# Token lists of a mixture-of-experts stage rebuilt with the tiles innermost

## The chip, the cores and the metric

One core of a Trainium2 chip runs the whole kernel in one launch. The time is that of the device in microseconds. It is given for single runs and as the median of several; the profile is that of one further execution. PE is the matmul engine (TensorE), PEld its weight loads, DVE the vector engine, ACT the scalar engine, POOL the GpSimd engine, SP the engine that only issues transfers.

## What is computed

Four residual blocks over 8192 tokens of 128 channels: a state-space block, a dense choice among 8 experts, attention, and last the block that the change is in. In it 48 experts each choose their own 256 tokens (the expert's best logits), run them through four small two-layer networks, weigh the result by a softmax over the chosen logits and add it to the tokens' rows:

```
cap = int(CAP_FACTOR * T / E)            # 256
logits = xf @ Wr.T                       # T = 8192 tokens, E = 48
vals, idx = jax.lax.top_k(logits.T, cap)
w = jax.nn.softmax(vals, axis=-1)
xg = xf[idx]
h = jax.nn.gelu(jnp.einsum('ecd,esdm->ecsm', xg, W1) + b1[:, None], approximate=False)
y = jnp.einsum('ecsm,esmk->ecsk', h, W2) + b2[:, None]
y = y.reshape(E, cap, D) * w[..., None]
out = jnp.zeros_like(xf).at[idx.reshape(-1)].add(y.reshape(-1, D))
```

## The kernel before

The last block is the function `chosen_experts`. Tokens lie as 64 tiles (`NTILE`) of 128 partitions. A search by halving (32 steps of `mark`, `add_up` and `narrow`) finds for each expert the cut above which 256 logits lie. Then the token numbers have to be written one behind the other into `slot_token`, two columns of 128 numbers per expert. That is done for eight experts at a time: a list q, of six lists in all.

A list is made in these steps. `test` (DVE) marks the chosen tokens, `chain` (DVE) selects them into `kept` and counts them along the tiles, `rank` (PE, five matmuls) adds the counts over partitions, and `digits` (DVE) turns a token's rank into its place, `slot`, and that into two digits of 16. `heat` (DVE) compares both digits with the constants 0 to 15 (`code`), giving the one-hot tensors `hot_a` and `hot_b` of 64 tiles x 16 x 8; `code_part` (ACT) multiplies `hot_b` by the partition number and `with_tile` (DVE) by the tile number, into `coded`. `invert` (PE) runs one matmul for each tile, with `hot_a` as weights and 256 columns of `coded`, and sums the 64 in one bank: there stand, for each place, the partition number and the tile number of its token. `collect` (DVE) joins them to a token number, `put` (PE, 16 matmuls with the constant `place`) brings them into the right partitions, and `tokens` (DVE) writes them out as integers.

The loop over the experts is written out by hand on every engine. POOL issues `add(e)`, the two indirect scatters with addition that write expert e (L1636), and behind it `gather(e + 4)`, the two indirect gathers of a later expert's rows (L1626). `add(e)` waits for `result(e)` of DVE and for the landing of the scatters of expert e - 1; a gather waits for its list (`slotted`) once in eight experts. PE runs for each expert `up` four times, `down`, `turn` (transposes of the gathered rows of the next expert) and `turn_back`; `turn_back(e - 1)` stands in the loop of expert e, behind `turn(e + 1)`. ACT runs `gelu`, `turn_out` and `y_out`. SP loads the experts' weights.

List 0 is made before the loop with nothing beside it, list 1 partly before it and partly beside experts 0 to 4, and each later list q beside experts 8q - 16 to 8q - 5: `steps(e)` gives the step k from 0 to 11 at which list q is in expert e. Before the change: `test` at k = 0, `chain` 1, `rank` and `digits` 3, the parts of `heat` 4 to 6, `code_part` 6 and 8, `invert` in halves of 32 matmuls at 7 and 9, `collect` 9, `put` and `tokens` 11. `place` is also the home of an earlier stage's tensor, so it has to keep its size.

## Time and profile before

| | |
|---|---|
| median of 3 runs | 3850.3 us (3845.7 to 3851.6) |
| profiled execution | 3841.5 us, span 3839.7 us |
| busy share PE / PEld / DVE / ACT / POOL | 86 / 61 / 71 / 58 / 72% |
| instructions | 68246 |
| mean granted clock of PE | 0.95 of 2.4 GHz |

The busy shares are means over four blocks with different limits; the change touches only the last of them, the last 530 us of the span. Times in the rows are microseconds from the start of the span. A row of the timeline has the start, the duration, engine, line, operation, output <- inputs, shape and count, and in brackets the idle time ahead of it and what ended it. A row of the windows has, for a stretch, its length and then each engine's busy time and number of instructions (PE, PEld, DVE, ACT, POOL), the granted clock as a share of 2.4 GHz, the share of DMA engines busy and the GB/s.

### The profile page before, as it was taken

Reading aid. Unit: us, or ns where it says so; the run is one execution under the profiler, and the core shown is the slowest. Engines: PE = TensorE matmul, PEld = TensorE weight load, DVE = VectorE, ACT = ScalarE, POOL = GpSimd, SP = SyncE. Lnnn points to the kernel's source line nnn. Section 1 sums busy time; section 2 is a strip of 40 time slices with the busy share of each in tenths; the row PEclk is TensorE's granted clock in tenths of the full one; section 3 lists DMA queues with packets and bytes.
Section 4 is the critical chain, followed back from the end, with each engine's and each line's share of the span. In section 5 each row is a group of like instructions: output and inputs, shape, how many; then the busy total and the mean of one; then the engine's idle time right before and its main releaser. Section 6 shows DMA issues by size and latency. Waiting matters only on the chain. (4 is left out here: it accounts for less than half of the span.)

```text
span 3839.7 us, 68246 instructions
## 1 busy us (share of the span) xinstructions
PE 3315.4 (86%) x25436; PEld 2328.6 (61%) x25505; DVE 2723.0 (71%) x4099; ACT 2215.3 (58%) x4247; POOL 2782.1 (72%) x1790
## 2 busy tenths in 40 slices
PE   3777887887787899999999999999999999547776
PEld 1333443343343687887777877887788777435553
DVE  4888888888886467666776667666766676785541
ACT  5778887887884455555555555555555555104443
POOL 3776777677675588878887888878887888107886
PEclk8899999999998899999999999999999999877887
DMA  4000000100000000000000000000000000103443
GB/s 124 28 28 33 28 27 22 39 27 22 33 28 6 17 7 2 7 7 7 2 7 7 7 4 4 7 7 7 2 7 7 7 2 7 37 2 65 85 86 71
DMA packets 75448, 88.60 MB, mean 23 GB/s; under 512 B 17696, under 2 KB 56224, under 8 KB 75040
## 3 DMA queue, kind: packets, MB, share of 16 engines
q1 hardware_dynamic: 56736, 69.82, 5.9%
q0 software_dynamic: 18432, 14.95, 2.6%
q8 instruction: 188, 3.08, 0.3%
q14 instruction: 92, 0.75, 0.1%
HBM read 68.23 MB, written 16.52 MB: 22 GB/s over the span
## 5 line engine op out<-in xcount | busy, mean ns | idle before, releaser
L1040 POOL TENSOR_SCALAR b_probs<-b_probs,b_inv 128x512 f32<-128x512 f32 x1024 | 1584.4, 1566 | 366.0 <-DVE b_inv L1197 364.2
L1076 ACT ACTIVATE b_probs<-b_s_ps,b_neg_max 128x512 f32<-128x512 f32 x1024 | 695.4, 694 | 648.8 <-DVE b_neg_max L1192 648.8
L341 POOL TENSOR_TENSOR choice_place<-a_h,a_c_row 128x1024 f32<-128x1024 f32 x256 | 545.8, 2137 | 254.8 <-DVE a_h L684 246.1
L1192 DVE TENSOR_REDUCE b_neg_max<-b_s_ps 128x2 f32<-128x1024 f32 x512 | 601.7, 1216 | 67.4 <-PE b_s_ps L1354 67.3
L684 DVE TENSOR_TENSOR_SCAN a_h<-key_home,a_drive 128x1024 f32<-128x1024 f32 x256 | 585.5, 2287 | 33.7 <-ACT key_home L483 1.2
L780 PE MATMUL a_y_ps<-choice_place,a_ident_f 128*128 128x512 f32 x1024 | 525.4, 638 | 69.4 <-POOL choice_place L341 45.1
L1366 PE MATMUL b_pt_ps<-attention_ident,b_probs 128*128 128x128 f32 x4096 | 558.6, 279 | 13.9 <-POOL b_probs L1040 11.8
L1366 PEld LDWEIGHTS b_pt_ps<-attention_ident,b_probs 128*128 128x128 f32 x4096 | 438.4, 141 | 147.2 <-issue 98.5
L1354 PE MATMUL b_s_ps<-b_k_t,b_q_t 64*128 64x256 f32 x4096 | 512.7, 390 | 2.0 <-ACT b_probs L1076 2.0
L1378 PEld LDWEIGHTS b_o_ps<-b_probs_t,b_v 128*64 128x64 f32 x8192 | 441.9, 137 | 114.9 <-ACT b_probs_t L1083 72.8
L1378 PE MATMUL b_o_ps<-b_probs_t,b_v 128*64 128x128 f32 x8192 | 503.8, 276 | 0.0
L1202 DVE COPY b_probs_t<-b_pt_ps 128x512 f32<-128x512 f32 x512 | 350.8, 685 | 167.6 <-PE b_pt_ps L1366 163.7
L1083 ACT ACTIVATE b_probs_t<-b_pt_ps 128x512 f32<-128x512 f32 x512 | 304.4, 595 | 281.7 <-PE b_pt_ps L1366 278.2
L1354 PEld LDWEIGHTS b_s_ps<-b_k_t,b_q_t 64*128 64x128 f32 x4096 | 375.2, 187 | 149.6 <-issue 86.4
L780 PEld LDWEIGHTS a_y_ps<-choice_place,a_ident_f 128*128 128x128 f32 x1024 | 189.9, 198 | 245.3 <-issue 147.7
L679 DVE TENSOR_TENSOR a_drive<-a_du,a_b_ps 128x1024 f32<-128x1024 f32 x256 | 313.4, 1224 | 24.2 <-POOL a_du L329 4.4
L1197 DVE RECIPROCAL b_inv<-b_sums 128x2 f32<-128x2 f32 x512 | 86.0, 170 | 237.0 <-ACT b_probs L1076 236.8
L1626 POOL DMA_INDIRECT c_xg<-token_rows,c_slot_token x96 | 118.4, 1233 | 170.8 <-DVE c_slot_token L1915 141.8
L1636 POOL DMA_INDIRECT out<-c_yw,c_slot_token x96 | 174.7, 1820 | 56.4 <-issue 25.6
L1076 ACT ACTIVATION_READ_ACCUMULATOR b_probs<-b_s_ps,b_neg_max 128x1 f32 x1024 | 215.4, 210 | 0.0
L773 PE MATMUL a_b_ps<-a_proj,a_pick_b 128*128 128x512 bf16 x240 | 96.0, 400 | 136.9 <-DVE a_drive L679 135.1
L482 ACT ACTIVATE key_home<-a_delta,a_a_neg 128x512 f32<-128x512 bf16 x256 | 183.4, 716 | 29.5 <-DVE a_h L684 23.3
(230 smaller groups left out, 4728.4 us busy)
## 6 DMA issues: line engine op xcount, KB each, us to landing
a_c_row<-a_c_rows SPq DMA_DIRECT2D x64, 512.0 KB, 3.8
c_w<-in_e_w SPq DMA_DIRECT2D x48, 256.0 KB, 2.6
out<-x_all SPq DMA_DIRECT2D x16, 256.0 KB, 2.3
token_rows<-b_xl SPq DMA_DIRECT2D x16, 256.0 KB, 2.3
c_w<-in_e_w SPq DMA_DIRECT2D x48, 64.0 KB, 2.8
token_rows<-x_all SPq DMA_DIRECT2D x1, 1536.0 KB, 11.5
c_xg<-token_rows,c_slot_token POOLq DMA_INDIRECT x96, 2.7
out<-c_yw,c_slot_token POOLq DMA_INDIRECT x96
```

Source lines behind the costliest of these rows:

```text
L341: pool.tensor_tensor(hc[:, n % 2, :, :], h[:, n % 4, :, :], c_row[:, n, :].unsqueeze(1).to_broadcast([P, 2, SEQ]), ALU.mult).then_inc(hc_m ...
L679: dve.tensor_tensor(drive[:, :, :], du[:, par, :, :], b_ps[:, :].unsqueeze(1).to_broadcast([P, 2, SEQ]), ALU.mult).then_inc(drove, 1)
L684: dve.tensor_tensor_scan(h[:, n % 4, :, :].rearrange("p a b -> p (a b)"), decay[:, n % 4, :, :].rearrange("p a b -> p (a b)"), drive[:, :, ...
L780: ins = pe.matmul(y_ps[:, k, :], ident_f[:, :], hc[:, n % 2, k, :], start=n == 0, stop=n == NST - 1)
L1040: pool.tensor_scalar(probs[:, g % 4, h, :], probs[:, g % 4, h, :], inv[:, g % 4, h:h + 1], None, ALU.mult).then_inc(evened, 1)
L1076: ins = act.activation(probs[:, g % 4, h, :], s_ps[:, g % 2, h, :], ACT.Exp, bias=neg_max[:, g % 2, h:h + 1], accum_out=sums[:, g % 2, h:h ...
L1083: act.activation(probs_t[:, g % 4, 0, :, :], pt_ps[:, 0, :, :], ACT.Copy).then_inc(turn_out_act, 1)
L1192: dve.tensor_reduce(neg_max[:, g % 2, :], s_ps[:, g % 2, :, :], AX.X, ALU.max, negate=True).then_inc(maxed, 1)
L1202: dve.tensor_copy(probs_t[:, g % 4, 1, :, :], pt_ps[:, 1, :, :]).then_inc(turn_out_dve, 1)
L1354: ins = pe.matmul(s_ps[:, g % 2, h, cols], q_t[own_rows, j % 2, t * P:(t + 1) * P], k_t[own_rows, j % 2, cols], start=half == 0, stop=half ...
L1366: ins = pe.transpose(pt_ps[:, h, kt, :], probs[:, g % 4, h, kt * P:(kt + 1) * P], ident[:, :])
L1378: ins = pe.matmul(o_ps[h * DH:(h + 1) * DH, t * P:(t + 1) * P], v[:, j % 2, kt, h * DH:(h + 1) * DH], probs_t[:, g % 4, h, kt, :], start=k ...
```

## The change

The tiles become the innermost dimension of every tensor of a list: `hot_a` and `hot_b` are now 16 x 8 x 64 tiles, `coded` 2 x 16 x 8 x 64. A comparison with one constant is one DVE instruction over 512 contiguous elements (`hot_low`, `hot_high`, 16 each), with no `code`, no casts and 16-bit digits. The weights and the columns of each matmul of `invert` are then read with a step of 64 elements, 128 bytes. `invert`, `code_part` and `with_tile` come in quarters of 16 tiles, at k = 7 to 10, 5 to 8 and 6 and 7 (two each). `tile_full` and the ACT instruction that filled it go. `collect` no longer joins the two numbers, `put` moves both in bf16, and `tokens` joins them. `rank(q)` moves ahead of `up(e, 2)` on PE; `rank(1)` goes behind `turn(0)`, and `chain(1)` waits until gather 0 is issued. `digits` comes at k = 2. Gather 8 moves behind `add(5)`. The Gelu table is loaded by a small instruction before the loop.

```
-        slot = sb("slot", [P, NTILE, 8], I32)
-        digit = sb("digit", [P, 2, NTILE, 8], I32)
...
-        hot_a = sb("hot_a", [P, NTILE, 16, 8], BF16)
+        slot = sb("slot", [P, 8, NTILE], I16)
+        digit = sb("digit", [P, 2, 8, NTILE], I16)
+        hot_a = sb("hot_a", [P, 16, 8, NTILE], BF16)
+        hot_b = sb("hot_b", [P, 16, 8, NTILE], BF16)
+        spread = sb("spread", [P, 16, 2, 2, 8], BF16)
...
+            def ahead(e):
+
+                if e == LEAD:
+                    return ()
+                if e == LEAD + 1:
+                    return 2 * LEAD, 2 * LEAD + 1
+                return (e + LEAD,) if e + LEAD < NE1 else ()
...
+            gather(0)
+            pool.sem_inc(first_sent, 1)
...
-            code_part(0, 0)
-            code_part(0, 1)
+            for k in range(4):
+                code_part(0, k)
+            act.activation(warm[:, :], part[:, :], ACT.Gelu)
...
-                for t in range(hf * HT, (hf + 1) * HT):
-                    ins = pe.matmul(o_ps[:, 0:256], hot_a[:, t, :, :].rearrange("p a e -> p (a e)"),
-                                    coded[:, t, :, :].rearrange("p a e -> p (a e)"),
+                for t in range(k * QT, (k + 1) * QT):
+                    ins = pe.matmul(o_ps[:, 0:256], hot_a[:, :, :, t].rearrange("p a e -> p (a e)"),
+                                    coded[:, :, :, :, t].rearrange("p c b e -> p (c b e)"),
                                     start=t == 0, stop=t == NTILE - 1)
...
-                dve.tensor_single_scalar(digit[:, 0, :, :], slot[:, :, :], 4, ALU.arith_shift_right)
+                dve.tensor_single_scalar(digit[:, 0, :, :], slot[:, :, :], -16, ALU.bitwise_and)
                 own(dve.tensor_single_scalar(digit[:, 1, :, :], slot[:, :, :], 15, ALU.bitwise_and))
-                dve.tensor_copy(slot_a[:, :, :], digit[:, 0, :, :])
-                own(dve.tensor_copy(slot_b[:, :, :], digit[:, 1, :, :]))
...
+            def hot_low(q):
+                wait(dve, inverted, 4 * q)
+                for b in range(16):
+                    ins = dve.tensor_scalar(hot_b[:, b, :, :], digit[:, 1, :, :], float(b), None, ALU.is_equal)
+                own(ins)
+                dve.sem_inc(hots, 1)
+
+            def hot_high(q, k):
+
+                for b in range(4 * k, 4 * k + 4):
+                    ins = dve.tensor_scalar(hot_a[:, b, :, :], digit[:, 0, :, :], float(16 * b), None, ALU.is_equal)
+                ins.then_inc(highs, 1)
...
             def collect(q):
-                dve.wait_ge(inverted, 2 * q + 2)
-                own(dve.tensor_copy(token[:, :, :], o_ps[:, 0:128].rearrange("p (b e) -> p b e", e=8)))
...
+                dve.wait_ge(inverted, 4 * q + 4)
                 wait(dve, placed, q)
...
+                for n in range(2):
+                    ins = dve.tensor_tensor(spread[:, :, n, :, :], o_ps[:, n * 128:(n + 1) * 128].rearrange(
+                        "p (b e) -> p b e", e=8).unsqueeze(2).to_broadcast([P, 16, 2, 8]),
+                        e_mask[:, :, :].unsqueeze(1).to_broadcast([P, 16, 2, 8]), ALU.mult)
```

On PE and DVE the order around the loop becomes:

```
             put(0)
+            turn(0)
             rank(1)
-            turn(0)
...
                 turn(e + 1) if e + 1 < NE1 else None
+                for q, k in steps(e):
+                    rank(q) if k == 3 else None
+                put(1) if e == 5 else None
                 up(e, 2)
...
             collect(0)
             tokens(0)
+            dve.wait_ge(first_sent, 1)
+            chain(1)
             digits(1)
-            heat(1, 0)
+            hot_low(1)
+            for k in range(2):
+                hot_high(1, k)
             for e in range(NE1):
+                collect(1) if e == 4 else None
+                tokens(1) if e == 5 else None
                 result(e)
```

## Rows read from the trace of the kernel before

**Rows 1.** Windows: five stretches of the last stage.

```profile
3413.90:3452.90 39.00, 16.91 (x103) 12.82 (x106) 30.90 (x34) 7.42 (x2) 0.02 (x1) 0.65 0.00 1
3452.90:3470.20 17.30, 10.36 (x39) 5.20 (x37) 9.61 (x12) 9.75 (x14) 10.80 (x8) 0.70 0.21 61
3470.20:3546.70 76.50, 56.89 (x331) 40.27 (x333) 41.05 (x57) 31.07 (x51) 55.59 (x33) 0.77 0.34 66
3546.70:3784.60 237.90, 189.51 (x1139) 131.55 (x1140) 101.48 (x173) 105.14 (x201) 193.39 (x128) 0.82 0.43 87
3784.60:3839.70 55.10, 27.36 (x144) 16.85 (x144) 6.28 (x21) 14.65 (x33) 33.30 (x24) 0.74 0.32 52
```

**Rows 2.** Waits from 3440 us on: total, times, longest.

```profile
POOL c_xg L1626 <- DVE c_slot_token L1915: 141.8, 1, 141.8
...
PE c_t_ps L1745 <- DMA c_xg<-token_rows,c_slot_token: 69.7, 26, 7.4
```

**Rows 3.** Timeline of list 0 and the start of the experts.

```profile
3412.24 0.85 PE L1703 MATMUL c_h_ps<-c_coded,choice_ones_b 128*128 128x96 bf16 x16 [0.73 <-DVE c_coded L1824]
...
3421.13 0.63 PE L1715 MATMUL c_r_ps<-c_run,choice_ones_b 128*128 128x512 bf16 x1
...
3421.56 0.63 PE L1717 MATMUL c_r_ps<-c_run,choice_ones_b 128*128 128x512 bf16 x1
...
3422.72 1.22 DVE L1869 SCALAR_TENSOR_TENSOR c_order<-c_r_ps,c_kept 128x1024 f32<-128x1024 f32 x1 [0.69 <-PE c_r_ps L1719]
...
3431.42 3.71 ACT L1656 ACTIVATE c_coded<-c_hot_b,choice_part 128x4096 bf16<-128x4096 bf16 x1 [110.62 <-DVEq L1890]
...
3435.19 5.51 PE L1729 MATMUL c_o_ps<-c_coded,c_hot_a 128*128 128x256 bf16 x32 [12.57 <-ACT c_coded L1656]
...
3442.03 3.67 PE L1729 MATMUL c_o_ps<-c_coded,c_hot_a 128*128 128x256 bf16 x32 [1.33 <-ACT c_coded L1656]
...
3446.86 4.87 PE L1737 MATMUL c_o_ps<-c_spread,choice_place 128*128 128x16 f32 x32 [1.17 <-DVE c_spread L1909]
...
3452.88 1.23 POOL L1626 DMA_INDIRECT c_xg<-token_rows,c_slot_token  x1 [141.85 <-DVE c_slot_token L1915]
...
3458.14 1.28 ACT L1667 ACT_TABLE_LOAD   x1
```

**Rows 4.** Groups by form, from 3440 us on: busy us, mean ns.

```profile
L1880 DVE TENSOR_TENSOR c_hot_b<-c_slot_b,choice_code 128x4096 bf16<-128x4096 bf16 x10 | 22.8, 2284 | 0.0
...
L1872 DVE SCALAR_TENSOR_TENSOR c_slot<-c_order 128x512 int32<-128x512 f32 x5 | 6.2, 1249 | 0.2
...
L1874 DVE TENSOR_SCALAR c_digit<-c_slot 128x512 int32<-128x512 int32 x5 | 2.1, 427 | 0.2
```

**Rows 5.** Groups by form, DVE in the search (3355 to 3414).

```profile
L1842 DVE TENSOR_SCALAR c_coded<-c_coded 128x1536 uint16<-128x1536 bf16 x2 | 1.1, 560 | 0.1
```

**Rows 6.** Timeline: POOL and DVE at single instructions.

```profile
3694.09 1.72 POOL L1636 DMA_INDIRECT out<-c_yw,c_slot_token  x1 [0.30 <-issue]
...
3694.39 0.43 DVE L1874 TENSOR_SCALAR c_digit<-c_slot 128x512 int32<-128x512 int32 x1
...
3697.44 2.61 POOL L1626 DMA_INDIRECT c_xg<-token_rows,c_slot_token  x1 [0.31 <-issue]
...
3783.30 0.97 POOL L1626 DMA_INDIRECT c_xg<-token_rows,c_slot_token  x1 [0.30 <-issue]
...
3784.62 1.62 POOL L1636 DMA_INDIRECT out<-c_yw,c_slot_token  x1 [0.35 <-issue]
...
3789.56 0.73 DVE L1924 TENSOR_SCALAR c_yw<-c_back_ps,c_xg,c_inv 128x128 f32<-128x128 f32 x2
...
3816.23 1.56 POOL L1636 DMA_INDIRECT out<-c_yw,c_slot_token  x1 [2.45 <-DMA out<-c_yw,c_slot_token]
```

**Rows 7.** Windows: two stretches of eight experts.

```profile
3608.00:3670.75 62.75, 48.72 (x295) 33.83 (x294) 31.46 (x50) 27.60 (x50) 51.33 (x32) 0.80 0.42 83
...
3731.48:3784.62 53.14, 44.31 (x264) 29.55 (x262) 8.17 (x28) 22.45 (x51) 41.52 (x32) 0.83 0.48 97
```

More of the change, by code:

```diff
@@ L1601, in steps, with quarter @@
             return [(q, e - (8 * q - 16)) for q in range(2, NPLACE) if 0 <= e - (8 * q - 16) < 12]
-        def half(hf):
-            return slice(hf * HT, (hf + 1) * HT)
+        def quarter(k):
+            return slice(k * QT, (k + 1) * QT)
         @block.sync
@@ L1643, in _ @@
             pool.wait_ge(rows_done, 16)
-            for e in range(LEAD):
+            gather(0)
+            pool.sem_inc(first_sent, 1)
+            for e in range(1, LEAD):
                 gather(e)
@@ L1647, in _ @@
                 add(e)
-                if e + LEAD < NE1:
-                    gather(e + LEAD)
+                for n in ahead(e):
+                    gather(n)
             pool.wait_ge(added, 32 * NE1)
@@ L1653, in _, with code_part @@
         def _(act):
-            def code_part(q, hf):
-                act.wait_ge(hots, 2 * q + hf + 1)
-                act.activation(coded[:, half(hf), 0, :], hot_b[:, half(hf), :, :].rearrange("p t a e -> p t (a e)"),
-                               ACT.Copy, scale=part[:, 0:1]).then_inc(coded_s, 1)
+            def code_part(q, k):
+                act.wait_ge(hots, q + 1)
+                act.activation(coded[:, 0, :, :, quarter(k)], hot_b[:, :, :, quarter(k)], ACT.Copy,
+                               scale=part[:, 0:1]).then_inc(coded_s, 1)
             def turn_out(e):
@@ L1784, in _ @@
             rank(0)
-            invert(0, 0)
-            invert(0, 1)
+            for k in range(4):
+                invert(0, k)
             put(0)
+            turn(0)
             rank(1)
-            turn(0)
             for e in range(NE1):
@@ L1797, in _ @@
                 up(e, 3)
-                invert(1, 0) if e == 1 else None
-                invert(1, 1) if e == 3 else None
-                put(1) if e == 4 else None
                 for q, k in steps(e):
-                    rank(q) if k == 3 else None
-                    invert(q, 0) if k == 7 else None
-                    invert(q, 1) if k == 9 else None
+                    invert(q, k - 7) if 7 <= k < 11 else None
                     put(q) if k == 11 else None
+                for k in range(4):
+                    invert(1, k) if e == min(k + 2, 4) else None
             down(NE1 - 1)
@@ L1952, in _ @@
             digits(0)
-            dve.wait_ge(filled, 1)
-            for k in range(3):
-                heat(0, k)
-            chain(1)
+            hot_low(0)
+            for k in range(4):
+                hot_high(0, k)
+            for k in range(4):
+                with_tile(0, k)
+            keep(1)
             collect(0)
             tokens(0)
+            dve.wait_ge(first_sent, 1)
+            chain(1)
             digits(1)
-            heat(1, 0)
+            hot_low(1)
+            for k in range(2):
+                hot_high(1, k)
             for e in range(NE1):
+                collect(1) if e == 4 else None
+                tokens(1) if e == 5 else None
                 result(e)
-                heat(1, 1) if e == 0 else None
-                heat(1, 2) if e == 1 else None
-                collect(1) if e == 3 else None
-                tokens(1) if e == 4 else None
+                if e == 0:
+                    hot_high(1, 2)
+                    hot_high(1, 3)
+                    with_tile(1, 0)
+                if e == 1:
+                    for k in range(1, 4):
+                        with_tile(1, k)
                 for q, k in steps(e):
-                    test(q) if k == 0 else None
+                    if k == 0:
+                        test(q)
+                        keep(q)
                     chain(q) if k == 1 else None
-                    digits(q) if k == 3 else None
-                    heat(q, k - 4) if 4 <= k <= 6 else None
-                    collect(q) if k == 9 else None
+                    digits(q) if k == 2 else None
+                    hot_low(q) if k == 3 else None
+                    if 4 <= k < 6:
+                        hot_high(q, 2 * k - 8)
+                        hot_high(q, 2 * k - 7)
+                    if 6 <= k < 8:
+                        with_tile(q, 2 * k - 12)
+                        with_tile(q, 2 * k - 11)
+                    collect(q) if k == 10 else None
                     tokens(q) if k == 11 else None
```

98 lines of the change are left out of this document (39 added, 59 removed).

## The prediction

> **What bounds the kernel now.** I read the time by stretches first, then the waits, then the timeline of the last stage. The change touches only that last stage, the choice of tokens and the 48 experts, which begins near 3310 us. Of it I cut five stretches [rows 1]: the lists of the first eight experts (3413.9 to 3452.9), the start of expert 0 (to 3470.2, the first row scatter), experts 0 to 7 (76.5 us), 8 to 39 (237.9 us), and the end (55.1 us). The reader is to see that two different things set the time.
>
> In the first stretch POOL does nothing. Its first gather waits 141.8 us for the first list [rows 2], and everything up to it is one chain through DVE, ACT and PE. Whatever shortens that chain comes off the end.
>
> Later POOL sets the pace. An undisturbed scatter instruction takes 1.62 us and a gather about 1.0 us with some 0.30 us between them [rows 6], so an expert costs 2 x 1.6 + 2 x 1.0 + 4 x 0.3 = 6.4 us, and eight cost 51.3 us. The eight experts from 3731.5 take 53.14 us, with 41.52 us of POOL busy; the eight from 3608.0, where DVE also builds a list, take 62.75 us, with 51.33 us busy for the same 32 instructions [rows 7]. So 9.8 us of the 11.4 us over the floor is POOL's own instructions becoming longer under DVE's work. One of them: the gather at 3697.44 takes 2.61 us, while the scatter at 3694.09, under DVE's digit instructions, takes 1.72 us [rows 6]. I compared each long POOL instruction with the DVE instructions above it: two-input bf16 ones cost POOL about 0.6 us per us, the one-input digit ones about 0.1 us per us. PE waits 69.7 us for gathered rows in this stage [rows 2], so PE has room beside POOL, though little at any one expert.
>
> **The first list, step by step.** Up to 3422.72, when `order` starts, nothing changes.
> Digits. `slot` reads 512 f32 with a stride and takes 1249 ns [rows 4], as long as `order` needs for 1024 in order, 1.22 us [rows 3]. Read in order it should take some 0.70 us. The two casts (0.34 us start to start, from rows of the form of `digit`) go; the digits on 16 bits take 0.3 instead of 0.43 us [rows 4]. `digits` ends at 3425.3 instead of 3426.8.
> Comparisons. 32 one-input instructions of 512 elements replace four two-input ones of 4096 at 2284 ns. The nearest row is the one-input instruction on 16 bits in the search, 1536 elements in 560 ns [rows 5]; short ones take near 0.18 us, so 512 take 0.3 us, and 0.22 us start to start, as neighbours overlap by some 0.09 us. Bounds: 0.19 us (a third of 560 ns), and 0.34 us if they only reach the rate of `digit`. I take 0.22: 16 make 3.5 us, 32 make 7.0 us against 8.8 us (bounds 6.1 and 10.9).
> ACT's product by `part` starts when all 16 of the low digit are done, 3428.9, instead of 3431.42 [rows 3]. Four quarters of 2048 elements cost 1.9 us each by 3.71 us for 4096 [rows 3], some 7.4 us together: done at 3436.3. DVE meanwhile makes the high digit (to 3432.4) and four tile products, half as long as the 2284 ns ones (to 3437.0).
> TensorE. 64 matmuls of 256 columns. At 1.2 GHz one takes 213 ns, at 2.4 GHz 107 ns; the first 32 took 5.51 us and the last 32 3.67 us [rows 3]. They can begin at 3433.6. If the stride costs nothing, 17 matmuls at 1.2 GHz and 47 at 2.4 GHz end at 3442.3, against 3445.70.
> What the stride costs no row shows. Floor: nothing, 107 ns. Ceiling: DVE's strided read in `slot`, (1249 - 160) / 512 = 2.1 ns per element, hence 540 ns for 256 columns. Between them lies the ratio of that row, half rate, 213 ns. I take the floor by the nearest row of PE itself: the matmul of L1715 jumps by 128 bytes eight times in its 512 columns and takes 0.63 us like its packed neighbour of L1717 [rows 3]. Eight jumps are few; this is my weakest step.
> After that: `collect` is two instructions from PSUM, 0.8 us instead of 1.1. `put` becomes 16 bf16 matmuls of 32 columns; the search's 16 of 96 columns take 0.85 us [rows 3] against 4.87 us for the f32 ones [rows 3], a gain of 3.9 us. `tokens` gains an instruction, +0.2 us. The first gather then starts at 3445.5 instead of 3452.88: **-7.4 us**.
>
> **From there to the first scatter.** `turn(0)` now stands ahead of `rank(1)` on PE, and `chain(1)` waits until gather 0 is issued. Before, `rank(1)` ran while PE waited for rows; now it ends at about 3452.6 and the first `up` starts after it, some 2 us later than it could. The Gelu table, 1.28 us at 3458.14 [rows 3], is loaded early (+0.5 us gained on the path). No 3.7 us ACT part stands between experts 0 and 1 any more, which brings `y_out(0)` forward by about 2.9 us. But DVE now has `digits(1)`, `hot_low(1)` and two quarters of the high digit ahead of `result(0)`, until about 3460.9. So the first scatter is at 3462.0 instead of 3470.2: **-8.2 us** in all, cumulative with the 7.4.
>
> **Experts 0 to 7** took 76.5 us, 25 over the floor. The pieces of list 1 are spread: PE's are 16 matmuls instead of 32, ACT's 1.9 us instead of 3.7. PE should no longer make POOL wait. There remain: POOL lengthened by DVE, some 10 us, and the moved gather. Gather 8 goes behind scatter 5: scatter 5 follows scatter 4 directly and waits for its landing, as at the end, where 2.45 us of idling show [rows 6]. Then `turn(8)` comes late for `result(6)`: from the end of a gather (3784.27) to the end of the `result` behind its `turn` (3790.3) pass 6.0 us [rows 6], of which gather 9 covers 2.6. Together +5 us for a move that costs nothing where its cover, PE running ahead, holds. 51.3 + 10 + 5 + 1 = 67 us: **-9.4 us**.
>
> **Experts 8 to 39.** Per list, DVE's two-input work falls: the comparisons' 8.8 us, which cost POOL 5.3 us, become 7.0 us of one-input work that costs 0.7 us if it behaves as the digits do, and `slot` (which also lengthened POOL) halves. I count 7 us of lengthening instead of 9.8, since the smaller pieces also meet POOL's instructions oftener. `rank(q)` now stands between `turn` and `turn_back`, on the short path from gathered rows to the next scatter, with some 1 us per list. Four stretches of eight go from 238.0 to about 228.6 us: **-9.4 us**. Quarters of 16 matmuls (1.7 us, or 3.4 us at 1.2 GHz) fit into PE's waits. The last experts and the 8 us behind POOL's last instruction stay. The 7.0 us copy that filled `tile_full` lay under the search, and one small load fewer lies at the start: nothing.
>
> **The sum:** -8.2 - 9.4 - 9.4 = **-27.0 us**. Against the profiled execution (3841.5 us, span 3839.7) it is 3814.5; that execution ran 8.8 us under the median of the runs, so the forecast of the median is 3850.3 - 27.0 = **3823 us**. Its own range is 3812 to 3836: the moved gather at twice its cost or at none, and comparisons at 0.19 to 0.34 us.
>
> **The rivals.**
> *Strided reading at half rate.* A matmul takes 213 ns at least. List 0 is 5.3 us later, each quarter takes 3.4 us or more beside 44.31 / 8 = 5.5 us of PE per expert [rows 7], in a POOL step of 62.75 / 8 = 7.8 us, about 1 us too much for four experts of each list. With 5 us for list 0, 4 for list 1 and 13 for the other four, -27 + 22 = -5 us: **3845 us**. For it: `slot`'s row. Against it: it is another engine's row.
> The Trainium skill's "SBUF — State Buffer", section "Door 1: The DMA port swizzle", says that lines in SBUF are 16 bytes long and that an access that goes to a new line each time pays a penalty; here each column is 128 bytes from the last. By that rule the time is this rival's rather than mine, and DVE's row agrees with it (half rate).
> *Slower: PE pays per element what DVE pays.* At 540 ns, 64 matmuls take 34.6 us. List 0 comes 26 us later than forecast; in each later list the quarters (8.6 us) and 5.5 us of expert outrun POOL's 7.8 us by 6 us four times over, 24 us for each of five lists: -27 + 26 + 120 = +119 us, **3969 us**. It decides from about 250 ns per matmul on. Against it: PE has kept its pace with every operand in the trace.
> *The comparisons block POOL as the old ones did.* At 0.6 us per us the 7.0 us cost 4.2 us per list instead of 0.7, over five lists 18 us back: **3841 us**. For it: most of the long POOL instructions lie under comparisons. Against it: 1.54 us of one-input instructions from 3694.39 lengthened the 1.6 us of one POOL instruction by 0.12 us [rows 6].
> The Trainium skill's "SBUF — State Buffer", section "Who interferes with whom", has DVE instructions in a two-port mode lock GpSimd out until they end. By that rule this rival's time would be right; the scatter at 3694.09 doesn't agree, though such short locks may hide between POOL's own accesses.
>
> **How the numbers follow.** Forecast 0.45; half rate 0.25; blocking 0.12; per-element price 0.08; other mishaps, such as DVE's `result` queued behind 16 comparisons or the moved gather costing twice, 0.10. The first three hold 0.82, from 3812 up to the half-rate case's own upper end, some 3856: the range is 3811 to 3857. Within 0.2% (7.7 us), about what a measurement of this kernel can tell from no change, is 3842.6 to 3858. Faster: 0.45, two fifths of half rate, half of blocking, and a little of the rest: 0.63. Same: half of half rate, half of blocking, some of the rest: 0.21. Slower: 0.16.
>
> **What would show it.** The matmuls of `invert`, 107 ns apart at 2.4 GHz, or 213, or 540. The comparisons 0.22 us apart. The first gather 7 us nearer to the end of the search, the first scatter 8 us. `put` under 1.5 us. The POOL instructions under comparisons, 1.6 and 1.0 us. A longer pause ahead of the scatter of expert 6. PE's idle time ahead of `turn` down by no more than the strided matmuls add. If the matmuls are longer than 213 ns the prediction is wrong whatever else holds; if they are 107 ns and POOL is still lengthened by 9 us per list, the third step is.

## The result and the profile after

| | before | after |
|---|---|---|
| median of the runs | 3848.5 us (3845.7 to 3851.6, 4 runs) | 3927.2 us (3921.0 to 3927.9, 4 runs) |
| ratio to before, 95% interval | | 1.0201 (1.0183 to 1.0218) |
| profiled execution, span | 3841.5, 3839.7 us | 3921.0, 3919.2 us |

The changed kernel is 79 us slower by the medians, 2.0%. The forecast was 27 us faster with a range of 3811 to 3857: the time lies outside it, on the other side.

The same five stretches as [rows 1], from the trace after (columns as there): up to the first gather, to the first scatter, to scatter 8, to scatter 40, the end.

```profile
3410.70:3460.70 50.00, 30.64 (x85) 11.77 (x85) 24.77 (x60) 9.17 (x6) 0.00 (x0) 0.51 0.00 0
3460.70:3477.70 17.00, 11.23 (x55) 6.42 (x55) 10.99 (x35) 6.92 (x14) 8.77 (x8) 0.73 0.22 63
3477.70:3571.90 94.20, 80.98 (x298) 41.32 (x299) 34.25 (x89) 33.47 (x56) 47.12 (x32) 0.71 0.29 55
3571.90:3863.40 291.50, 251.72 (x1082) 136.29 (x1080) 93.04 (x259) 106.52 (x207) 180.96 (x128) 0.76 0.36 71
3863.40:3919.20 55.80, 26.12 (x144) 16.48 (x144) 6.27 (x21) 14.66 (x33) 33.39 (x24) 0.74 0.33 52
```

The first stretch is 11 us longer, experts 0 to 7 take 94.2 us against 76.5 and experts 8 to 39 take 291.5 against 237.9. The start of expert 0 and the end did not move. In the fourth stretch PE is busy 62 us more, POOL 12 us less: the bound has gone from POOL to PE. The timeline of list 0 shows where.

```profile
3419.53 1.23 DVE L1880 SCALAR_TENSOR_TENSOR c_order<-c_r_ps,c_kept 128x1024 f32<-128x1024 f32 x1 [0.70 <-PE c_r_ps L1726]
3420.79 0.69 DVE L1883 SCALAR_TENSOR_TENSOR c_slot<-c_order 128x512 int16<-128x512 f32 x1
...
3422.05 3.32 DVE L1891 TENSOR_SCALAR c_hot_b<-c_digit 128x512 bf16<-128x512 int16 x16
3425.46 7.68 ACT L1665 ACTIVATE c_coded<-c_hot_b,choice_part 128x2048 bf16<-128x2048 bf16 x4 [114.81 <-DVEq L1893]
...
3428.76 4.62 DVE L1902 TENSOR_TENSOR c_coded<-c_hot_b,choice_tile_no 128x2048 bf16<-128x2048 bf16 x4
3430.12 27.72 PE L1738 MATMUL c_o_ps<-c_coded,c_hot_a 128*128 128x256 bf16 x64 [10.70 <-DVE c_coded L1902]
...
3458.76 0.61 PE L1746 MATMUL c_o_ps<-c_spread,choice_place 128*128 128x32 bf16 x16 [0.92 <-DVE c_spread L1911]
...
3460.72 1.23 POOL L1625 DMA_INDIRECT c_xg<-token_rows,c_slot_token  x1 [152.92 <-DVE c_slot_token L1920]
```

All pieces but one have their forecast sizes. The 64 matmuls of `invert` take 27.72 us, 433 ns each, where 8.7 us were in the sum (before: 5.51 and 3.67 us for 32 each [rows 3]). The search also ended 3.2 us earlier in this execution than in the one of before; its end differs by up to 9 us between executions of kernels that don't touch it, so from here on stretches are compared and not clock readings. Two of the experts with a quarter of list 2, with what POOL waits for:

```profile
3622.38 7.08 PE L1738 MATMUL c_o_ps<-c_coded,c_hot_a 128*128 128x256 bf16 x16 [1.41 <-DVE c_coded L1902]
...
3634.38 0.17 DVE L1928 RECIPROCAL c_inv<-c_back_ps 128x1 f32<-128x1 f32 x1 [11.01 <-PE c_back_ps L1782]
...
3634.61 7.04 PE L1738 MATMUL c_o_ps<-c_coded,c_hot_a 128*128 128x256 bf16 x16
...
3635.59 2.34 POOL L1643 DMA_INDIRECT out<-c_yw,c_slot_token  x1 [6.08 <-DVE c_yw L1932]
```

A quarter takes 7.0 us, more than POOL's whole 6.4 us per expert. PE's own work on the expert comes behind it, so `turn_back` is late, `result` waits 11.01 us and the scatter 6.08. From expert 9 to 34 the steps from scatter to scatter are 10.8 to 13.4 us at the experts with a quarter and 6.4 to 7.7 at the others. The waits from 3440 us on sum it up:

```profile
POOL out L1643 <- DVE c_yw L1932: 118.2, 22, 15.2
...
DVE c_spread L1911 <- PE c_o_ps L1738: 22.5, 1, 22.5
```

Before, the first of these was 22.7 us in 10 times:

```profile
POOL out L1636 <- DVE c_yw L1924: 22.7, 10, 4.8
```

### The profile page after: what moved, and what is told of

Its sections match the earlier page's. It is cut to its first block and busy times, and to the rows that moved or that the text cites. A ratio compares the mean times of both kernels' runs of the same rounds, so it can differ in the third digit from the quotient of the medians.

```text
span 3919.2 us, 68318 instructions
## 1 busy us (share of the span) xinstructions
PE 3427.2 (87%) x25409; PEld 2332.2 (60%) x25409; DVE 2702.4 (69%) x4267; ACT 2211.0 (56%) x4259; POOL 2760.5 (70%) x1790
## 5 line engine op out<-in xcount | busy, mean ns | idle before, releaser
L678 DVE TENSOR_TENSOR a_drive<-a_du,a_b_ps 128x1024 f32<-128x1024 f32 x256 | 313.5, 1224 | 25.8 <-POOL a_du L328 4.4
L1643 POOL DMA_INDIRECT out<-c_yw,c_slot_token x96 | 166.8, 1737 | 150.8 <-DVE c_yw L1932 118.2
L1676 ACT ACTIVATE c_hid<-c_h_ps,choice_b 128x256 f32<-128x256 f32 x192 | 89.7, 474 | 256.1 <-PE c_h_ps L1763 255.6
L1625 POOL DMA_INDIRECT c_xg<-token_rows,c_slot_token x96 | 103.4, 1077 | 181.9 <-DVE c_slot_token L1920 152.9
```

Source lines behind the costliest of these rows:

```text
L678: dve.tensor_tensor(drive[:, :, :], du[:, par, :, :], b_ps[:, :].unsqueeze(1).to_broadcast([P, 2, SEQ]), ALU.mult).then_inc(drove, 1)
```

## The experiments

Each ratio is to the kernel before, run beside the variant. The next table gives the medians, and the stretches of one profiled execution of each by POOL's rows: from the start of `test(0)` (the end of the search) to the first gather, to the first scatter, to scatter 8, to scatter 40.

| kernel | median us | ratio, 95% | to gather 0 | to scatter 0 | to scatter 8 | to scatter 40 |
|---|---|---|---|---|---|---|
| before | 3848 to 3851 | 1 | 39.0 | 17.3 | 76.4 | 238.0 |
| after | 3927.2 | 1.0183 to 1.0218 | 50.0 | 17.0 | 94.3 | 291.4 |
| inner8 | 3950.5 | 1.0237 to 1.0271 | 51.7 | 17.0 | 98.1 | 306.6 |
| inner4 | 3830.7 | 0.9933 to 0.9966 | 37.1 | 16.9 | 76.9 | 224.6 |
| inner2 | 3821.5 | 0.9920 to 0.9947 | 32.5 | 17.0 | 72.4 | 228.4 |
| weights64 | 3817.5 | 0.9904 to 0.9932 | 32.7 | 17.0 | 72.2 | 226.0 |
| inner2_rank | 3823.4 | 0.9916 to 0.9944 | 32.4 | 17.0 | 75.7 | 222.6 |
| inner2_gather | 3814.4 | 0.9892 to 0.9922 | 32.4 | 17.0 | 65.6 | 225.2 |
| gather_rank | 3814.0 | 0.9883 to 0.9917 | 32.5 | 17.0 | 68.0 | 220.9 |
| put_only | 3835.2 | 0.9944 to 0.9972 | 34.5 | 18.5 | 71.9 | 235.6 |
| after_gather | 3920.6 | 1.0168 to 1.0198 | 50.0 | 17.0 | 87.2 | 291.5 |

The stretches are single executions: in experts 8 to 39 inner2 and weights64, whose orders are the same, differ by 2.4 us. Differences of that size say nothing by themselves.

**The stride by itself.** A kernel of its own: groups of 64 matmuls, with about 13 us of idle time ahead of each, whose operands are read with a step. It computes nothing of the reference and was executed once.

```
cols(t, n, step) = t[:, 0:n * step].rearrange("p (n s) -> p n s", s=step)[:, :, 0]
pe.matmul(ps[:, 0:256], cols(a, 128, 1), cols(a, 256, step), ...)   # 64 times; step 1, 2, 4, 8, 16, 64
```

> A kernel of its own with nothing of the reference in it (its output is the input x copied): 20 groups of 64 matmuls on PE, each group on its own line, with about 13 us of idling ahead of each group. The moving operand (256 columns) or the weights (128) are read with steps of 1 to 64 elements. 
The timeline of PE. L49 to L69: moving operand of 256 bf16 columns at steps of 1, 2, 4, 8, 16, 64 elements. L73 to L81: stationary operand at 4, 8, 64. L85: both at 64. L93 to L105: 32 moving columns, stationary operand at 1, 4, 8, 64.

```profile
22.25 9.88 PE L49 MATMUL ps<-a 128*128 128x256 bf16 x64 [22.25 <-DVE f L38]
45.12 8.92 PE L53 MATMUL ps<-a 128*128 128x256 bf16 x64 [12.98 <-DVE pad L43]
67.03 14.67 PE L57 MATMUL ps<-a 128*128 128x256 bf16 x64 [12.98 <-DVE pad L43]
94.68 29.07 PE L61 MATMUL ps<-a 128*128 128x256 bf16 x64 [12.98 <-DVE pad L43]
136.74 29.60 PE L65 MATMUL ps<-a 128*128 128x256 bf16 x64 [12.99 <-DVE pad L43]
179.32 27.75 PE L69 MATMUL ps<-a 128*128 128x256 bf16 x64 [12.98 <-DVE pad L43]
220.06 9.97 PE L73 MATMUL ps<-a 128*128 128x256 bf16 x64 [12.98 <-DVE pad L43]
243.01 8.78 PE L77 MATMUL ps<-a 128*128 128x256 bf16 x64 [12.98 <-DVE pad L43]
264.77 9.84 PE L81 MATMUL ps<-a 128*128 128x256 bf16 x64 [12.98 <-DVE pad L43]
287.60 30.23 PE L85 MATMUL ps<-a 128*128 128x256 bf16 x64 [12.99 <-DVE pad L43]
...
373.32 1.89 PE L93 MATMUL ps<-a 128*128 128x32 bf16 x64 [12.98 <-DVE pad L43]
388.19 2.29 PE L97 MATMUL ps<-a 128*128 128x32 bf16 x64 [12.98 <-DVE pad L43]
403.47 4.17 PE L101 MATMUL ps<-a 128*128 128x32 bf16 x64 [12.98 <-DVE pad L43]
420.62 5.97 PE L105 MATMUL ps<-a 128*128 128x32 bf16 x64 [12.98 <-DVE pad L43]
```

It is nearly all the moving operand: with its columns 64 elements apart the group takes 27.75 us (434 ns a matmul), with the stationary ones 64 apart 9.84 us, like no stride. Both at 64 take 30.23 us, 2.5 more than the moving one alone; the changed kernel, which has both, shows 27.72. A step of 2 is free, 4 costs 229 ns a matmul, 8 and more 434 to 463. The steps fall together if 16 bytes are one unit: with four bf16 columns in 16 bytes nothing is lost, with two the time is 14.67 us, with one 28 to 30 us. So each 16 bytes that are touched cost 27.75 / 64 / 256 = 1.7 ns (14.67 / 64 / 128 = 1.8). The stationary operand's stride shows clearly only where the matmul above it is short: 32 columns, 1.89 to 5.97 us.

None of the three theories held in full. The first was right on step 64 and wrong on step 4 (107 ns expected, 229 found) and on the weights (215 ns expected, 9.84 / 64 = 154 found). One thing this kernel leaves mixed: the bf16 groups at steps 8, 16 and 64 ran at a granted clock of 0.50, those at 2 and 4 at 0.82. The changed kernel has the same matmuls at both levels. Two of its quarters, with the clock as the last number but two:

```profile
3622.38:3629.46 7.08, 7.08 (x17) 3.06 (x18) 0.99 (x1) 1.00 (x1) 5.86 (x5) 0.50 0.31 46
3658.33:3665.37 7.04, 7.04 (x18) 3.01 (x17) 2.98 (x4) 0.48 (x1) 4.88 (x3) 0.93 0.22 20
```

At 0.50 and at 0.93 the quarter takes the same time, so the price is the stride's and not the clock's.

**The changed kernel with 4 and 8 tiles innermost.** The layout of `coded`, `hot_a`, `hot_b` and `digit` is cut into blocks of TI tiles; the order of the work stays. The edit on `coded` and on the matmul:

```diff
-        coded = sb("coded", [P, 2, 16, 8, NTILE], BF16)
+        coded = sb("coded", [P, TB, 2, 16, 8, TI], BF16)      # TI = 4 or 8, TB = NTILE // TI
...
-                    ins = pe.matmul(o_ps[:, 0:256], hot_a[:, :, :, t], coded[:, :, :, :, t], ...)
+                    ins = pe.matmul(o_ps[:, 0:256], hot_a[:, t // TI, :, :, t % TI],
+                                    coded[:, t // TI, :, :, :, t % TI], ...)
```

> The changed kernel with four tiles innermost instead of 64: hot_a, hot_b and coded are 16 blocks x 16 x 8 x 4 tiles, the digit instructions read slot in that order. PE's columns are then 8 bytes apart, two in each 16 bytes. Comparisons, pieces and order of the work stay. Theory 1 (line rule): a matmul of invert takes 107 ns at 2.4 GHz (213 at 1.2 GHz), the first list's 64 matmuls some 9 us instead of 27.7, the scatters no longer wait 5 us in each expert with a quarter, and the kernel lands where the prediction put it, 3815 to 3830 us. Theory 2 (packing): the matmuls stay at 430 ns and the time at 3927. A rival that the spread pieces and the moved waits are what costs: the time stays above 3850 though the matmuls are fast.

> As the one with four, but eight tiles innermost: PE's columns are 16 bytes apart, each in a new 16 bytes. Theory 1 (line rule): 430 ns per matmul as with 128 bytes, and the time of the changed kernel, 3915 to 3930 us. A theory in which the distance itself costs (banks, or a fetch of 32 or 64 bytes): faster than 430 ns and a time between.

inner4 (8 bytes from column to column) is 0.5% faster than before, just outside the 3815 to 3830 us expected of it, and its matmuls are not at the 107 ns of its theory. inner8 (16 bytes) is slower than 64 innermost, where 3915 to 3930 us was expected. The list matmuls of list 0 in inner4, and a quarter further on:

```profile
3434.00 14.89 PE L1741 MATMUL c_o_ps<-c_coded,c_hot_a 128*128 128x256 bf16 x64 [10.70 <-DVE c_coded L1907]
```

```profile
3600.41 3.83 PE L1741 MATMUL c_o_ps<-c_coded,c_hot_a 128*128 128x256 bf16 x16
```

That is 233 and 239 ns a matmul, near the 229 of step 4. In inner8 a quarter takes 7.48 us where 64 innermost has 7.04; the kernel of strides has the same order, 29.07 us at step 8 and 27.75 at 64. Over 20 quarters and list 0 that is some 10 us of the 23 between them. Most of the rest is seen in PE's other matmuls. The stretch of experts 8 to 39, in inner8, inner4 and inner2:

```profile
3586.38:3892.98 306.60, 267.37 (x1083) 138.37 (x1081) 91.91 (x259) 106.47 (x208) 182.47 (x129) 0.69 0.35 67
3545.58:3770.16 224.58, 180.75 (x1079) 110.29 (x1077) 92.35 (x258) 105.94 (x207) 178.83 (x129) 0.92 0.47 92
3535.75:3764.18 228.43, 171.40 (x1049) 114.99 (x1045) 90.88 (x254) 103.56 (x203) 180.10 (x129) 0.83 0.47 90
```

PE is busy 15.6 us longer in inner8 than in the changed kernel (251.7), but the list matmuls give only 6.4 of it (104.7 against 98.3). The others ran at a lower granted clock, 0.69 against 0.76: `up` took 103.8 us instead of 98.4. Why the clock stands lower, and why 16 bytes are dearer than 128, stays open.

**Two innermost, and the stationary operand alone left as in the change.** The first is inner4's edit with TI = 2. The second:

```diff
-        hot_a = sb("hot_a", [P, TB, 16, 8, TI], BF16)
+        hot_a = sb("hot_a", [P, 16, 8, NTILE], BF16)
...
-                    ins = pe.matmul(o_ps[:, 0:256], hot_a[:, t // TI, :, :, t % TI], ...)
+                    ins = pe.matmul(o_ps[:, 0:256], hot_a[:, :, :, t], ...)
```

> The changed kernel with two tiles innermost instead of 64, so that a tile's column in the moving operand lies 4 bytes from the next: four columns per 16-byte line. Line theory (TensorE's moving operand costs 1.66 ns per 16-byte line that it touches, as the rows of pace have it at steps 4 to 64): 64 lines take 106 ns, so a list matmul takes its full pace of about 107 ns against 213 in inner4; the 64 matmuls of list 0 end 6.8 us earlier than in inner4, a quarter takes 1.7 us instead of 3.4 between the experts, and the median is 3820 to 3825 us. Rival (213 ns in inner4 is the price of any step over one): the median stays at that of inner4, 3831 us, and the list matmuls at 213 ns. Second rival (VectorE's comparisons write runs of 32 bytes and lose their pace of 0.21 us): matmuls at 107 ns, but the sixteen comparisons in a row take over 5 us, and the median is 3830 us or above.

> inner2 with the high digit's indicators (the stationary operand) alone back in the layout of the changed kernel, all 64 tiles innermost, 128 bytes between a tile's neighbouring columns; the moving operand stays two innermost. Moving-operand theory (a stride in the weights is loaded under the 256-column matmul before): list matmuls at 107 ns as in inner2, median within 2 us of inner2. Rival (weight loads with 128-byte steps cost in the kernel too, where 128 columns have to be read in 107 ns): 200 ns or more per matmul, median 3830 us or above.

List 0 in inner2, then in weights64:

```profile
3433.42 10.10 PE L1741 MATMUL c_o_ps<-c_coded,c_hot_a 128*128 128x256 bf16 x64 [10.86 <-DVE c_coded L1907]
```

```profile
3435.34 10.41 PE L1742 MATMUL c_o_ps<-c_coded,c_hot_a 128*128 128x256 bf16 x64 [10.78 <-DVE c_coded L1908]
```

With 4 bytes from column to column the matmuls are back at the pace of before (a quarter takes 2.00 us at a granted clock of 1.00 and 3.57 at 0.50; before, the last 32 of list 0 took 3.67 us at 1.00). The median is 3821.5 us: with the stride made harmless, the rest of the change is 27 us faster than before by the medians. The stationary operand at 128 bytes costs 0.10 us a quarter (2.10 us), and the median is 4.0 us lower, not higher, where it was expected within 2 us; the intervals overlap. Strided reading of the moving operand alone turned -27 into +79 us.

**The moved gather, and the moved rank.** Both orders were taken back, singly and together, and the gather also in the changed kernel. The gather's is the order of before. The rank's is not quite: `rank(q)` stands behind the fourth `up` again, but at k = 2 and not 3, as `digits` now comes at k = 2.

```diff
             def ahead(e):
-                if e == LEAD:
-                    return ()
-                if e == LEAD + 1:
-                    return 2 * LEAD, 2 * LEAD + 1
                 return (e + LEAD,) if e + LEAD < NE1 else ()
```

```diff
-                for q, k in steps(e):
-                    rank(q) if k == 3 else None
                 put(1) if e == 5 else None
                 up(e, 2)
...
                 for q, k in steps(e):
+                    rank(q) if k == 2 else None
                     invert(q, k - 7) if 7 <= k < 11 else None
```

> inner2 with the gather of expert 8 back where the kernel before has it, behind scatter 4 (each expert's scatter is followed by the gather four ahead). The prediction priced the move at +5 us on the steps of experts 4 to 6, with list 1 late. If that holds also with the list matmuls at their full pace, this kernel is 3 to 5 us faster than inner2, the steps 4 to 7 together shorter by that. Rival (the move lets scatter 5 go while list 1 is being finished, and something of equal length is saved at step 5): within 1 us of inner2. Rival on the other side: gather 8 waits for the tokens of list 1 and holds scatter 5 behind it: 2 to 5 us slower than inner2.

> inner2 with the rank matmuls of lists 2 to 5 back behind the fourth up step of the expert before, instead of between its second and third. The prediction priced the move at +1 us per list, +4 us in all, as 12 matmuls of 512 columns (about 2.9 us) then stand ahead of up 2 and 3 and the down of that expert. If so: 3 to 4 us faster than inner2. Rival (POOL is the pace of that step and TensorE has slack there): within 1 us of inner2. Rival: ranks one expert earlier, as here, make nothing late, but the test behind them on VectorE moves the end by under 1 us either way.

> inner2 with both orders undone: gather 8 behind scatter 4 again, and the rank matmuls behind the fourth up step again. If the rank's place costs nothing, as inner2_rank against inner2 has it (3823.4 against 3821.5), this stands within 2 us of inner2_gather (3814.4). If its cost was hidden behind the late list 1 in inner2, and comes out where that is gone, it is 3 us or more faster than inner2_gather, some 3811 us.

> The changed kernel as it is (64 tiles innermost, list matmuls at 433 ns), with the gather of expert 8 back behind scatter 4. In inner2 this took 7 us off. Theory (the price is scatter 5 going straight behind scatter 4 and gathers 8 and 9 both late for experts 8 and 9, whatever the list matmuls cost): 4 to 7 us faster than the changed kernel, some 3921 us. Rival (with two quarters of 7 us in a row at expert 4, list 1 is late itself, and gather 8 behind scatter 4 waits for it with scatter 5 behind): no faster than the changed kernel, or slower by up to 5 us.

The gather's move costs 7.1 us by the medians and 6.8 in the stretch of experts 0 to 7 (72.4 against 65.6); in the changed kernel 6.6 and 7.1. POOL in inner2 from scatter 4 to scatter 6:

```profile
3500.47 2.83 POOL L1645 DMA_INDIRECT out<-c_yw,c_slot_token  x1 [3.38 <-DVE c_yw L1937]
3503.61 1.58 POOL L1645 DMA_INDIRECT out<-c_yw,c_slot_token  x1 [0.30 <-issue]
3507.60 1.56 POOL L1645 DMA_INDIRECT out<-c_yw,c_slot_token  x1 [2.41 <-DMA out<-c_yw,c_slot_token]
...
3519.30 2.35 POOL L1645 DMA_INDIRECT out<-c_yw,c_slot_token  x1 [3.17 <-DVE c_yw L1937]
```

Scatter 5 waits 2.41 us for the landing of scatter 4, and scatter 6 waits 3.17 us for its result, both as the prediction had them. With the gather back, POOL has no wait over 0.30 us between scatters 4 and 6. Three pairs show the gain, the third being inner2_rank and gather_rank (75.7 and 68.0 us); it is above the 3 to 5 us expected of inner2_gather.

The rank's move saves nothing and costs nothing in the medians (3823.4 against 3821.5, and 3814.0 against 3814.4), where 3 to 4 us were expected. The stretches hint at two effects that cancel: put back, it gives 5.8 and 4.3 us in experts 8 to 39 and takes 3.3 and 2.4 us in experts 0 to 7. The first is not far above what single executions differ by: taking the gather back, which moves nothing behind expert 8, changed the same stretch by 3.2 and 1.7 us. In experts 0 to 7 the place behind the fourth `up` puts `rank(2)` beside the first quarter of list 1; that this is the reason is read from the order and was not tried by itself.

**The bf16 put alone**, in the kernel before: `place` and `spread` in bf16, the two parts of a token number in separate columns, joined behind.

```diff
-    ("place", [P, 16, P], F32, "place"),
+    ("place", [P, 2 * 16, P], BF16, "place"),
...
-        spread = sb("spread", [P, 16, 2, 8])
+        spread = sb("spread", [P, 16, 2, 2, 8], BF16)
...
-                    ins = pe.matmul(i_ps, place[:, b, :], spread[:, b, :, :].rearrange("p h e -> p (h e)"),
+                    ins = pe.matmul(o_ps[:, 256:288], place[:, b, :], spread[:, b, :, :, :].rearrange("p c h e -> p (c h e)"),
```

> The kernel before with one part of the change alone: the sixteen matmuls that put the collected slots in their places take bf16 operands (32 columns: the two digits of a token number apart) instead of f32 ones, and the two digits are joined behind them. Theory of the prediction: in list 0 the put falls from 4.87 us to 0.6 and the joining adds 0.2, the copies ahead of it lose some 0.3, so the first gather comes 4 us earlier, and the whole is 4 to 5 us faster than before, 3843 to 3845 us. Rival (the put is hidden in the other lists and its gain in list 0 is given back before the first scatter): within 1 us of before. Rival: in lists 1 to 5 the f32 put also kept TensorE for 5 us of an expert's 6.4, and the gain is 6 to 9 us.

The put and what follows it in list 0:

```profile
3446.67 0.57 PE L1738 MATMUL c_o_ps<-c_spread,choice_place 128*128 128x32 bf16 x16 [0.85 <-DVE c_spread L1908]
...
3448.58 1.23 POOL L1627 DMA_INDIRECT c_xg<-token_rows,c_slot_token  x1 [137.43 <-DVE c_slot_token L1917]
```

In list 0 it gains 4.4 us, as expected. By the medians it gains 15.6 us in all (interval 10.8 to 21.6), by the traces some 10: 3.3 at the first scatter, 4.5 in experts 0 to 7, 2.4 in 8 to 39. None of the three expectations reached 10. By the medians that is over half of the 27 us that inner2 gives, by the traces half of its 20 (6.8, 4.0 and 9.5).

**Comparisons and products done twice**, in inner2_gather, for lists 2 to 5; a second pass waits for the first.

```diff
-                for b in range(16):
+                for b in tuple(range(16)) * (2 if q > 1 else 1):
```

```diff
-                dve.tensor_tensor(coded[:, quarter(k), 1, :, :, :], hot_b[:, quarter(k), :, :, :], numbers, ALU.mult)
+                for n in range(2 if q > 1 else 1):
+                    dve.tensor_tensor(coded[:, quarter(k), 1, :, :, :], hot_b[:, quarter(k), :, :, :], numbers, ALU.mult)
```

> inner2_gather with each of the 32 comparisons of lists 2 to 5 done twice (the second pass waits for the first): 7 us more of one-input work with the fast mode on VectorE per list, 28 us in the stage of the experts 8 to 39. The prediction priced the lengthening of GpSimd's instructions by such work at 0.1 us per us. If so: GpSimd's busy time in the stage rises by about 3 us, the stage by 3 us and what VectorE's results come later by, the median is 3817 to 3822 us. Rival (comparisons block GpSimd as VectorE's two-input bf16 work does, 0.6 us per us): GpSimd busy for 15 to 17 us more, the median 3830 us or above.

> The counterpart of compare_twice: inner2_gather with the four products by the tile number of lists 2 to 5 (two-input bf16 work, 1.2 us each) done twice, the second waiting for the first: 4.9 us more of two-input work on VectorE per list, some 19 us in the experts 8 to 39. In the trace of before such work lengthened GpSimd's instructions by some 0.6 us per us. If that is what lengthens them: GpSimd's busy time in the stage goes from 267 to 275 us or more (it meets GpSimd about two thirds of the time), where 23 us more of comparisons added 0.6. Rival (the kind of the work makes no difference, and lengthening was no cost of the comparisons' old form): GpSimd's busy time within 2 us of 267.

Medians 3822.5 us (0.9906 to 0.9935) and 3817.3 us (0.9903 to 0.9930). POOL's two groups from 3440 us on (count, busy us, mean ns, idle before and its releasers): inner2_gather, then the comparisons twice, then the products twice.

```profile
L1640 POOL DMA_INDIRECT out<-c_yw,c_slot_token x96 | 161.1, 1678 | 58.3 <-DVE c_yw L1932 26.1 <-issue 24.7 <-DMA out<-c_yw,c_slot_token 7.5
L1627 POOL DMA_INDIRECT c_xg<-token_rows,c_slot_token x96 | 106.4, 1108 | 164.3 <-DVE c_slot_token L1920 135.3 <-issue 27.7 <-DMA out<-c_yw,c_slot_token 0.6
```

```profile
L1640 POOL DMA_INDIRECT out<-c_yw,c_slot_token x96 | 160.7, 1674 | 68.9 <-DVE c_yw L1936 33.7 <-issue 23.7 <-DMA out<-c_yw,c_slot_token 11.5
L1627 POOL DMA_INDIRECT c_xg<-token_rows,c_slot_token x96 | 107.3, 1118 | 165.0 <-DVE c_slot_token L1924 136.3 <-issue 27.1 <-DVE c_yw L1936 0.9
```

```profile
L1640 POOL DMA_INDIRECT out<-c_yw,c_slot_token x96 | 165.3, 1722 | 57.0 <-issue 25.4 <-DVE c_yw L1935 24.1 <-DMA out<-c_yw,c_slot_token 7.5
L1627 POOL DMA_INDIRECT c_xg<-token_rows,c_slot_token x96 | 107.3, 1118 | 164.3 <-DVE c_slot_token L1923 135.4 <-issue 27.1 <-DVE c_yw L1935 1.5
```

128 more comparisons (27 us by 0.21) leave POOL's busy time where it was (267.5 and 268.0 us). They cost 8 us by the medians, just over what was expected, and the traces show it in results that come later (the wait for `c_yw` 33.7 instead of 26.1 us). 16 more products (19.5 us by 1.22) go with 5.1 us more of busy time, 0.26 us per us, under the 8 expected. But inner2, weights64, inner2_rank, inner2_gather and gather_rank, whose DVE work is the same, lie between 267 and 273 us. So neither the 5.1 us nor a price of 0.1 us per us for comparisons (3 us) can be told from nothing; that comparisons do not cost 0.6 us per us (16 us) is plain.

## Why the prediction was wrong, step by step

**The step that failed: the stride of the list matmuls, taken at the floor.** The prediction had 8.7 us for the 64 of list 0, 107 ns each at the high clock and 213 at the low one. Measured: 433 ns each, 27.72 us, and 7.04 to 7.08 us for each later quarter at either clock. The row it took the floor from was the wrong one. The operand of L1715 is one column of `run` per expert, repeated 64 times (`to_broadcast([P, 8, NTILE])`): in 512 columns it touches 8 places, while a list matmul touches 256 in 256 columns. The rows of steps 2 and 4 show that what counts is how many columns share 16 bytes. The ceiling came from a row of DVE and was nearer: 540 ns against 433. With both ends named, a floor of 107 and a ceiling of 540, the sum stood on the end that the weaker row bore.

**List 0, the rest: right.** From `order` to the last digit 2.5 us (forecast 2.6), comparisons 0.21 us apart (0.22), ACT's quarters 7.68 us (7.4), the products 4.62 (4.6), `invert` free to start 19.4 us behind `test(0)` (19.7), `collect` 0.76 (0.8), the put 0.61 (under 0.9). In inner2 the first gather comes 32.5 us behind `test(0)`, forecast 31.6: its matmuls needed 10.1 us instead of 8.7, at a granted clock of 0.72 over these 10.1 us. Gather to first scatter took 17.0 us where 16.5 was forecast, in every variant with the change's order.

**Experts 0 to 7: undersized.** Forecast 67 us, in it 5 us for the moved gather. With harmless stride they took 72.4, the move costing 6.8. So the move was seen and sized nearly right, the rest was 65.6 instead of 62. And that rest has other parts than forecast. The stretch in inner2_gather, and POOL's wait for results in it:

```profile
3467.79:3533.36 65.57, 48.44 (x323) 32.94 (x323) 37.15 (x94) 33.72 (x58) 47.30 (x33) 0.87 0.41 77
POOL out L1640 <- DVE c_yw L1932: 16.2, 6, 6.1
```

The longest of these waits, 6.1 us, lies ahead of the stretch; the other five come to 10 us, 8.5 more than the 0.30 us that is there anyway, where the sum had 1 ("PE should no longer make POOL wait"). POOL's instructions were lengthened by 5.7 us (47.3 against 8 x 5.2 = 41.6), where the sum had 10. Two errors that partly cancel.

**Experts 8 to 39: right but for the stride, in part by luck.** Forecast 228.6, inner2 228.4 us. POOL's lengthening: busy 193.4 us before [rows 1], 181.0 after and 180.1 in inner2, 3.1 to 3.3 us less per list where 2.8 was forecast. But the terms that the prediction prints, four times 2.8 us gained and four times 1 us lost to `rank(q)`, make 7.2 us and not its 9.4. That `rank(q)` costs 1 us per list the stretches allow (1.1 to 1.5) and the medians do not show.

**A gain put down to the wrong part.** The sum counted the put in list 0 alone. By put_only's trace it gives 3.3 us up to the first scatter and 6.9 more behind it (4.5 and 2.4), where each later list has some 3.5 us of put matmuls less on PE (4.1 us of f32 ones before, 0.6 of bf16 ones); that this is what gains it is argued, not tried. The prediction gave its 9.4 and 9.4 us there to shorter POOL instructions and spread pieces alone. So the sum came out right (-25.8 us by inner2's ratio, interval -31 to -20) with a share that was wrong. By the traces it is not even right: inner2's stretches are shorter by 6.8, 4.0 and 9.5 us, 20 in all, where 8.2, 9.4 and 9.4 were forecast. Where the other 6 or 7 us of the medians lie no trace shows, as the one profiled execution of before was 7 us faster than its median.

**The rivals.** Half rate came true in inner4: 3830.7 us where 3845 was forecast. List 0 cost 4.6 us over inner2 (forecast 5) and experts 0 to 7 cost 4.5 (forecast 4). The rule "1 us too much for four experts of each list" was too dark: experts 8 to 39 took 224.6 us, no longer than inner2's. There the list matmuls took some 23 us more by the trace (52.8 against 29.5), but PE was busy only 9.4 us more: the granted clock was 0.92 and not 0.83, and an `up` matmul took 425 ns instead of 463. *PE pays per element* was the case, given 0.08. Its formula holds: at 433 ns a quarter of 6.9 us outruns POOL by 4.6 us, twenty times, and list 0 by 19; -27 + 19 + 92 = +84 us, measured +79. Against inner2 the parts are 17.5 us for list 0, 21.9 in experts 0 to 7 (formula 18) and 63.0 in 8 to 39 (formula 74), so part of the closeness is errors that cancel. The fault was in the chance, not in the mechanism. *Blocking* did not come: POOL's busy time fell from 293.1 to 270.2 us.

The Trainium skill's "Advanced Engine Details and Errata", section "SBUF Cachelines", has 16-byte lines, full performance for accesses that stay in a line and at least two hits needed on one. The trace agrees on the 16 bytes and on a price for a new line each time. It does not agree that two are enough: with two columns per line a matmul took 229 ns, with four 139 ns, the same as with a packed operand (8.92 and 9.88 us for 64). The prediction had the rule of the lines beside its half-rate rival and gave it less weight than the row of a matmul whose operand touches eight places.

## What to carry to other kernels

Before a layout makes TensorE read its moving operand with a step, count its columns per 16 bytes: at the high clock four bf16 columns ran at full pace, two at about half, one at under a third (2.00, 3.83 and 7.04 us for 16), and a stride in the stationary operand hid under 256 moving columns but for 0.10 us in 16. A blocked layout, two tiles innermost instead of all, kept both the comparisons at their 0.21 us (3.32 us for 16 in either) and the matmul at its pace: the shape alone was worth 106 us here. And when a price lies between two far rows, ask of each what it has in common with the new case, not which engine it belongs to.

The best kernels of these runs are inner2_gather and gather_rank, 3814 us, 0.99 of before (0.988 to 0.992): the change with two tiles innermost and gather 8 where it was.

## What the runs showed of the hardware

- A moving operand that touches 16 new bytes with every column, or every second one, costs 1.7 to 1.9 ns for each 16 bytes at either clock. One per column: a quarter of the changed kernel took 7.08 us at a granted clock of 0.50 and 7.04 at 0.93, and list 0 took 433 ns a matmul at 0.50. One per two columns: a quarter of inner4 took 3.84 us at 0.53 and 3.83 at 1.00. With four columns in 16 bytes the clock shows: 3.57 us at 0.50 and 2.00 at 1.00 in inner2.
- In list 0 of the changed kernel PE ran 27.7 us of these matmuls without a pause, and the granted clock stayed at 0.50 from the first to the last.
- f32 operands show the same edge at other steps: 128 matmul records of 256 columns took 30.2 us packed, 32.0 at step 2, and 58.1 at step 4, where each column has 16 bytes to itself, all at a granted clock of 0.91 to 0.95. That is 1.8 ns for each 16 bytes at the high clock too.
- A scatter on GpSimd can be held through a run of VectorE instructions. In inner2 the scatter of expert 0 took 5.31 us. Of these, 1.25 us lay beside one-input comparisons (L1902), the rest beside two-input products and tests that followed without a pause. In inner2_gather the same scatter ended before the product began and took 1.62 us. That the two-input instructions held it is likely by this and was not tried by itself.

```profile
3462.97 1.69 DVE L1902 TENSOR_SCALAR c_hot_a<-c_digit 128x512 bf16<-128x512 int16 x8
3463.34 5.31 POOL L1645 DMA_INDIRECT out<-c_yw,c_slot_token  x1 [5.91 <-DVE c_yw L1937]
3464.59 1.21 DVE L1907 TENSOR_TENSOR c_coded<-c_hot_b,choice_tile_no 128x2048 bf16<-128x2048 bf16 x1
```
